# All loaded arrays laid by partition in DRAM, and the second attention's query product in plain fp32

## The chip, the cores and the metric

The kernel runs on all 8 cores of one Trainium2 chip. Each core works on 4 of 32 sequences (256 tokens of width 256) and no core talks to another. The metric is device time in microseconds of the slowest core, the median over runs of the kernel. Each core has five engines with queues of their own: TensorE (PE in the profile, with PEld for its weight loads), VectorE (DVE), ScalarE (ACT), GpSimd (POOL) and SyncE (SP), which issues the loads. They are ordered among each other by semaphores alone.

## What is computed

Two layers, each an attention and a feed-forward part with residuals:

```python
x = x + xattn0(layernorm(x), ctx)             # 16 heads, 4 key groups, RMS norm and rope on q and k
x = x + (layernorm(x) @ sum_r(factors[r])) / sqrt(8) + bias
x = x + xattn1(layernorm(x), ctx, seg_id)     # latent attention, below
x = x + ffn1(layernorm(x))                    # low-rank-modulated gated MLP, width 1024
```

The second attention projects its input to 96 numbers per token and makes queries of them:

```python
kv_c   = kv @ W_kvc                                   # 64 per key
q_c    = q @ W_dq                                     # 96 per token
q_nope = (q_c @ W_uq)   ...                           # 16 heads x 128
q_rope = (q_c @ W_qr)   ...                           # 16 heads x 64, then rope
k_nope = (kv_c @ W_uk)  ...
scores = (q_nope . k_nope + q_rope . k_rope) * scale  # masked by seg_id
```

The kernel never forms `q_nope` and `k_nope`. It folds `W_uq` and `W_uk` of each head into a matrix of 96 x 64 (the absorbed query weights), so that one product `q_c @ [W_uq W_uk^T | W_qr]` gives 64 + 64 numbers per head, and the scores are taken against `kv_c` and the rope key, 128 columns.

## The kernel before

The 256 tokens of a core are two blocks of 128 (`t` = 0, 1). Everything is fp32; weights that meet an fp32 operand often are split by hand into a high part (a copy in the type fp32r) and a low part (the rest), and `matmul3` (L108) makes three products of them: high x low, low x high, high x high.

*Loads.* SyncE issues nearly all loads at the start, in the order in which they are needed: `x`, `ctxT`, `wk_ctx`, `wk`, the table `first`, group 0 of `wq`, `wv_ctx`, `wv`, groups 1 to 3 of `wq`, four groups of `wo`, then `key_w`, `wkvc`, `late`, `wqr`, `bias` and `seg` (L271 to L297). They share one queue, q1 in the profile. Most arrays lie in DRAM as they come, and the load rearranges them (`(c p) n -> p c n`): a partition gets two or more pieces, one for each 128 rows, of 1 KB (rows of 256 numbers) or 2 KB (rows of 512, or a group of 512 columns of `wq`). A few (`mla_q`, `mla_v`, `mod_w`, `late`) are laid by partition on the host already, by `by_partition` in `layout`, and come as one run for each partition. `mla_q` and `mla_v` are issued once seven chunks and all values are projected (L299), the factors, `mod_w` and the FFN weights later still.

*First attention.* TensorE projects twelve chunks of 512 columns (`project`, keys and query groups, in the order of `CHUNKS`). For a query group, ScalarE makes the high part of its weights when it has landed (`query_high`, L517), VectorE the low part (`query_low`, L938). Then a chunk goes through squares (ScalarE, L566), mean (VectorE, L945), power (GpSimd, L351), norm (VectorE, L968), rope (VectorE, L977 to L979, and GpSimd, L359) and transposition (TensorE, L1330) into scores, softmax and values. Every engine's order is written out by hand at the end of its block; an engine waits in that order whatever else is ready. VectorE's order has the segment mask (L1035, which waits for `bias` and `seg`) between chunks 4 and 5.

*Between them*, side jobs for the second attention run in the gaps, all in the PSUM bank `n_ps`: the key weights (L1406), the latent keys (L1413, rope on VectorE and GpSimd, L389, transposed at L1420), the fold of the query weights in two halves (`fold_queries`, L1430) and of the value weights in four (`fold_values`, L1442). Each half of the query fold is copied from PSUM as a high part by ScalarE (L659) and as a low part by VectorE (L1051). The rope columns `wqr` are loaded into a tile of their own, and split likewise (L655, L1046).

*Second attention.* For each token block `compress` (L1475) gives the 96 numbers per token in PSUM; ScalarE copies the high part (L670), VectorE the low part (L1056). `queries2` (L1478) then makes four heads at a time, 512 columns, as a `matmul3`: four calls for each token block, eight in all, at L111 to L113. Each is followed by a copy (`nope`, ScalarE L678), a rope (VectorE L1068 to L1070, GpSimd L396), transpositions (L1501) and a copy (L686) into the scores (L1513, L1517).

Of the kernel before, what the change touches and what calls it, by code (L numbers as in the profile page):

```python
# [82 lines left out]
job_ready wkr_done kv_act kv_rope kv_add kvT_done wqahi_done wqalo_done wn_done mask_done dve_step  # L83
qc_ready0 qc_ready1 qchi_done0 qchi_done1 qclo_done0 qclo_done1
# [31 lines left out]
def program(nc, dram):  # L116
    with ExitStack() as ctx:  # L117
# [43 lines left out]
        wqa_hi = wqah_arena("wqa_hi", 0, [QC, H, P], F32R)  # L161
        wqa_lo = wqa_arena("wqa_lo", 0, [QC, H, P], F32R)
# [4 lines left out]
        wn, wqr_raw = wn_arena("wn", 0, [P, H // 2, D]), wn_arena("wqr_raw", 0, [QC, H, R])  # L167
# [62 lines left out]
        qcT_hi, qcT_lo = sb("qcT_hi", [QC, TT, P], F32R), sb("qcT_lo", [QC, TT, P], F32R)  # L230
# [39 lines left out]
        def _(sp):  # L270
            def weights(dst, src, sem):  # L271
                sp.dma_start(dst, dram[src].rearrange("(c p) n -> p c n", p=P)).then_inc(sem, 16)

            sp.dma_start(xres[:], dram["x"].rearrange("(t p) d -> p t d", p=P)).then_inc(s["x_in"], 16)
# [45 lines left out]
            sp.dma_start(wd_raw[:], dram["w_downT"].rearrange("(f p) n -> p f n", p=P)).then_inc(s["wd_in"], 16)  # L320
# [191 lines left out]
        def _(act):  # L512
# [140 lines left out]
            def rope_query_weights():  # L653
                act.wait_ge(s["wqr_in"], 16)
                act.activation(wqa_hi[:, :, KC:], wqr_raw[:], ACT.Copy).then_inc(s["wqahi_done"], 1)  # L655

            def query_fold(k):
                act.wait_ge(s["job_ready"], 4 + k)
                act.activation(wqa_hi[:, HH * k:HH * (k + 1), 0:KC], n_ps[0:QC, :].rearrange("p (h c) -> p h c", h=HH), ACT.Copy  # L659
                               ).then_inc(s["wqahi_done"], 1)  # L660

            def value_fold(k):
                act.wait_ge(s["job_ready"], 6 + k)

# [110 lines left out]
            rope_query_weights()  # L775
# [49 lines left out]
            compressed_high(0)  # L825
# [21 lines left out]
            compressed_high(1)  # L847
# [51 lines left out]
        def _(dve):  # L899
# [144 lines left out]
            def rope_query_weights():  # L1044
                dve.wait_ge(s["wqahi_done"], 1)
# [129 lines left out]
            rope_query_weights()  # L1175
# [9 lines left out]
            query_fold(0)  # L1185
# [5 lines left out]
            query_fold(1)  # L1191
# [25 lines left out]
            compressed_low(0)  # L1217
# [15 lines left out]
            compressed_low(1)  # L1233
# [45 lines left out]
        def _(pe):  # L1279
# [53 lines left out]
            def transpose_x(layer, t):  # L1333
# [5 lines left out]
                if layer == 3:  # L1339
                    pe.wait_ge(of("qclo_done", 1) if t == 0 else of("ha_done", 0), 1)  # L1340
# [82 lines left out]
            def fold_queries(k):  # L1423
                pe.wait_ge(s["mla_q_in"], 16)
                if k:
                    pe.wait_ge(s["wqalo_done"], 2)
                else:
                    pe.wait_ge(s["kvT_done"], 1)
                for h in range(HH):
                    last = pe.matmul(n_ps[0:QC, h * KC:(h + 1) * KC], wuqT[:, HH * k + h], wukT[:, HH * k + h], start=True, stop=True)  # L1430
                last.then_inc(s["job_ready"], 1)

            def fold_values(k):
# [3 lines left out]
                else:  # L1437
                    pe.wait_ge(s["wqalo_done"], 3)
# [426 lines left out]
def layout(inputs):  # L1865

    a = {}
    for n in ("wq", "wk", "wv", "wo", "wk_ctx", "wv_ctx"):
        a[n] = inputs["L0_xattn_" + n]
    a["factors"], a["ffn_bias"] = inputs["L0_ffn_factors"], inputs["L0_ffn_bias"]  # L1870
    w = {n: np.asarray(inputs["L1_xattn_W_" + n]) for n in ("kvc", "dq", "uq", "qr", "uk", "kr", "uv", "o")}
    def by_partition(x):

        return x.reshape(-1, P, x.shape[1]).transpose(1, 0, 2).reshape(P, -1)

    f = {n: np.asarray(inputs["L1_ffn_" + n]) for n in ("ln1_w", "ln2_w", "Wq", "Wk", "Wv", "Wo", "A", "B", "W_in_base", "W_up_base", "W_down")}
# [8 lines left out]
             key_w=np.concatenate([w["kvc"].T, w["kr"]], 1), wkvc=w["kvc"], wqr=w["qr"],  # L1885
# [3 lines left out]
             wb=f["B"], w_inT=f["W_in_base"].T, w_upT=f["W_up_base"].T, w_downT=f["W_down"].T)  # L1889
# [4 lines left out]
    return [dict(shared, in_x=np.ascontiguousarray(x[k]), in_ctxT=np.ascontiguousarray(ctx[k].T),  # L1894
# [11 lines left out]
```

## Time and profile before

| | |
|---|---|
| median of 3 runs | 178.21 us (178.2 to 179.89) |
| the profiled execution, its own time | 178.04 us |
| span of its slowest core (6) | 176.2 us |
| spans of cores 0 to 7 | 172.6, 175.7, 175.6, 173.1, 175.6, 174.1, 176.2, 174.1 us |
| busy share of the span on core 6 | PE 86%, PEld 66%, DVE 59%, ACT 56%, POOL 51% |
| moved by DMA | 19.03 MB in 10608 packets |

The span runs from a core's first to its last instruction; the time of the execution has 1.84 us around it. The profile's page and the rows below are those of core 6, where not said otherwise. Busy shares are averages over stages with different limits: the first 35 us are loads and projections, from 60 us on the loads are few.

### The profile page before, as it was taken

To read this page: it belongs to the slowest core of one execution; us is meant where nothing else is said; L and a number is where in the kernel's file an instruction comes from. 1 tells how busy PE (TensorE), PEld (TensorE's weight loads), DVE (VectorE), ACT (ScalarE), POOL (GpSimd) and SP (SyncE) were. 2 spreads that over 40 slices of the span, in tenths; PEclk is the share of its full clock that TensorE was granted. 3 is DMA by queue.
4 is the path that set the end of the run, shared out by engine and by line. 5 is a ranking of instruction groups with operands and counts; after the bars stand their busy time and mean duration, and the time that the engine had idled before them with its cause. 6 is when DMAs were issued, how large, how long until landed. Compare 5 with 4: busy or idle time off the path is not lost. (4 is left out here: it accounts for less than half of the span.)

```text
span 176.2 us, 3262 instructions; the slowest of 8 cores (172.6 to 176.2 us)
## 1 busy us (share of the span) xinstructions
PE 151.2 (86%) x1090; PEld 116.4 (66%) x1090; DVE 104.3 (59%) x230; ACT 98.8 (56%) x309; POOL 90.1 (51%) x96
## 2 busy tenths in 40 slices
PE   0376977797998999999989986998999989978993
PEld 0123554484986976999868754776877767766892
DVE  1634679899679654525415479149656532869760
ACT  2126593799597588566426673444772467336320
POOL 1243346765798939777406997549443560052000
PEclk9999999999999999999999999999999999999999
DMA  5799999319982111249854000000000000000010
GB/s 153 207 241 265 326 304 254 100 33 372 279 331 87 55 45 59 60 138 306 334 118 165 4 2 0 4 2 0 4 0 0 4 0 0 4 0 0 0 33 32
DMA packets 10608, 19.03 MB, mean 108 GB/s; under 512 B 1040, under 2 KB 7376, under 8 KB 10208
## 3 DMA queue, kind: packets, MB, share of 16 engines
q1 hardware_dynamic: 10448, 18.76, 34.5%
q8 instruction: 9, 0.15, 0.3%
q10 hardware_dynamic: 144, 0.07, 0.1%
q14 instruction: 7, 0.06, 0.1%
HBM read 18.56 MB, written 0.26 MB: 107 GB/s over the span
## 5 line engine op out<-in xcount | busy, mean ns | idle before, releaser
L372 POOL TENSOR_TENSOR prob<-prob,s_inv 128x512 f32<-128x512 f32 x16 | 17.1, 1066 | 22.2 <-DVE s_inv L1012 19.6
L351 POOL TENSOR_TENSOR rs<-ms,minus_half 128x4 f32<-128x4 f32 x12 | 14.1, 1178 | 10.5 <-DVE ms L945 10.0
L359 POOL TENSOR_TENSOR qr<-qc,qs 128x512 f32<-128x512 f32 x10 | 12.7, 1269 | 6.9 <-DVE qs L979 6.9
L615 ACT ACTIVATE probT<-t_ps 128x512 f32<-128x512 f32 x16 | 9.5, 596 | 11.0 <-PE t_ps L1371 10.9
L1397 PE MATMUL out_ps<-wo,att 128*128 128x256 f32 x64 | 15.2, 381 | 0.0
L566 ACT ACTIVATE sq<-q_ps 128x128 f32<-128x128 f32 x48 | 12.6, 283 | 3.9 <-PE q_ps L113 3.5
L1397 PEld LDWEIGHTS out_ps<-wo,att 128*128 128x128 f32 x64 | 11.5, 190 | 1.6 <-issue 0.4
L602 ACT ACTIVATE prob<-s_ps,s_bias 128x128 f32<-128x128 f32 x32 | 11.3, 376 | 1.2 <-DVE s_bias L987 1.1
L396 POOL TENSOR_TENSOR qf<-qc,qs 128x256 f32<-128x256 f32 x8 | 6.0, 752 | 10.8 <-DVE qs L1070 10.8
L1371 PE MATMUL t_ps<-ident,prob 128*128 128x128 f32 x64 | 9.9, 277 | 1.9 <-POOL prob L372 1.9
L566 ACT ACTIVATION_READ_ACCUMULATOR sq<-q_ps 128x1 f32 x48 | 10.3, 215 | 0.0
L415 POOL TENSOR_TENSOR wg_lo<-wg_raw,wg_hi 128x512 fp32r<-128x512 f32 x8 | 10.2, 1271 | 0.0
L977 DVE TENSOR_TENSOR qc<-qn,cos_w 128x512 f32<-128x512 f32 x10 | 9.3, 932 | 0.9 <-POOL qr L359 0.9
L379 POOL TENSOR_TENSOR fsum<-fsum,fac 128x512 f32<-128x512 f32 x7 | 9.0, 1285 | 1.7 <-DMA fac<-in_factors 1.7
L1371 PEld LDWEIGHTS t_ps<-ident,prob 128*128 128x128 f32 x64 | 7.4, 140 | 3.6 <-POOL prob L372 2.3
L968 DVE TENSOR_TENSOR qn<-q_ps,rs 128x512 f32<-128x512 f32 x12 | 8.2, 685 | 2.5 <-POOL rs L351 1.5
L111 PE MATMUL q_ps<-wq_hi,xT_lo 128*128 128x512 f32 x16 | 7.4, 462 | 2.5 <-DVE wq_lo L938 1.4
L609 ACT ACTIVATE prob<-sq 128x512 f32<-128x512 f32 x8 | 5.0, 631 | 7.0 <-DVE sq L1004 6.9
L1358 PE MATMUL s_ps<-keysT,qT 128*128 128x128 f32 x64 | 8.5, 276 | 0.2 <-ACT prob L602 0.2
L1358 PEld LDWEIGHTS s_ps<-keysT,qT 128*128 128x128 f32 x64 | 8.1, 191 | 0.7 <-issue 0.4
L1010 DVE TENSOR_REDUCE s_sum<-prob 128x8 f32<-128x512 f32 x8 | 5.5, 685 | 5.0 <-ACT prob L609 5.0
L1383 PE MATMUL o_ps<-probT,vals 128*128 128x256 f32 x32 | 8.4, 385 | 0.0
(244 smaller groups left out, 427.8 us busy)
## 6 DMA issues: line engine op xcount, KB each, us to landing
mla_v<-in_mla_v SPq DMA_DIRECT2D x1, 2560.0 KB, 15.0
wq_raw<-in_wq SPq DMA_DIRECT2D x4, 512.0 KB, 15.0
wo<-in_wo SPq DMA_DIRECT2D x4, 512.0 KB, 16.3
fac<-in_factors SPq DMA_DIRECT2D x7, 256.0 KB, 2.7
mla_q<-in_mla_q SPq DMA_DIRECT2D x1, 1280.0 KB, 7.1
mod_w<-in_mod_w SPq DMA_DIRECT2D x1, 1024.0 KB, 8.3
wg_raw<-in_w_upT SPq DMA_DIRECT2D x1, 1024.0 KB, 10.3
wg_raw<-in_w_inT SPq DMA_DIRECT2D x1, 1024.0 KB, 12.4
```

The costliest lines, as they stand in the source:

```text
L351: pool.tensor_tensor(rs[:, j % 2], ms[:, j % 2], minus_half[:, 0:G], ALU.pow).then_inc(s["rs_done"], 1)
L359: pool.tensor_tensor(qr[:, n % 2], qc[:], qs[:], ALU.add).then_inc(s["radd_done"], 1)
L372: pool.tensor_tensor(p, p, along(s_inv[:, v % 2, 0:blocks], 2, 512 // blocks), ALU.mult).then_inc(s["pn_done"], 1)
L379: pool.tensor_tensor(fsum[:], fsum[:], fac[:, r % 2], ALU.add).then_inc(s["fadd_done"], 1)
L415: pool.tensor_tensor(wg_lo[:, row, cols], wg_raw[:, row, cols], wg_hi[:, row, cols].bitcast(F32), ALU.subtract).then_inc(s["wglo_done"], 1)
L566: last = act.activation(sq[:, g], q_ps[j % 2][:, g * HD:(g + 1) * HD], ACT.Square, accum_out=ss[:, j % 2, g:g + 1])
L602: last = act.activation(prob[:, b, k * P:(k + 1) * P], s_ps[:, k * P:(k + 1) * P], ACT.Exp, bias=s_bias[:, b, k:k + 1], accum_out=s_sum[:, ...
L615: act.activation(probT[:, v % 2], t_ps[:], ACT.Copy).then_inc(s["pt_done"], 1)
L977: dve.tensor_tensor(qc[:], qn[:, j % 2], along(cos_w[:, k], 1, G), ALU.mult)
L1358: pe.matmul(s_ps[:, k * P:(k + 1) * P], qT[:, b, q, 2 * h:2 * h + 2].rearrange("p h t -> p (h t)"), keysT[:, SPT * t + q, g], start=k == 0 ...
L1371: last = pe.transpose(t_ps[:, k * P:(k + 1) * P], prob[:, v % 2, k * P:(k + 1) * P], ident[:])
L1397: last = pe.matmul(out_ps[:, t * D:(t + 1) * D], att0[:, u % 2, h], wo[:, g * HPG + h], start=g == 0 and h == 0, stop=g == G - 1 and h == ...
```

## The change

Two parts. First, the host lays every loaded array by partition, and SyncE loads it with a plain copy of one run for each partition; the order of the loads and their semaphores stay. A group of `wq` and of `wo` is an array of its own. Second, the absorbed query weights and the compressed query are no longer split: `wqa` is one plain fp32 tile, into whose rope columns `wqr` lands directly, in pieces of 64 numbers; VectorE's low parts (L1046, L1051 twice, L1056 twice) and ScalarE's copy of the rope columns (L655) go, and each `queries2` is one plain fp32 product. The waits on VectorE's low parts become waits on ScalarE's copies, and `queries2` waits for `wqr` itself.

```diff
-        wqa_hi = wqah_arena("wqa_hi", 0, [QC, H, P], F32R)
-        wqa_lo = wqa_arena("wqa_lo", 0, [QC, H, P], F32R)
+        wqa = wqah_arena("wqa", 0, [QC, H, P])
...
-        qcT_hi, qcT_lo = sb("qcT_hi", [QC, TT, P], F32R), sb("qcT_lo", [QC, TT, P], F32R)
+        qcT = sb("qcT", [QC, TT, P])
...
+            def rows(dst, src, sem):
+
+                sp.dma_start(dst.rearrange("p c n -> p (c n)"), src).then_inc(sem, 16)
+
             def weights(dst, src, sem):
-                sp.dma_start(dst, dram[src].rearrange("(c p) n -> p c n", p=P)).then_inc(sem, 16)
-
-            sp.dma_start(xres[:], dram["x"].rearrange("(t p) d -> p t d", p=P)).then_inc(s["x_in"], 16)
+                rows(dst, dram[src], sem)
+
+            weights(xres[:], "x", s["x_in"])
...
-                sp.dma_start(wq_raw[:, g], dram["wq"][:, g * QW:(g + 1) * QW].rearrange("(c p) n -> p c n", p=P)
-                             ).then_inc(s[f"wq_in{g}"], 16)
+                rows(wq_raw[:, g], dram["wq"][g], s[f"wq_in{g}"])
...
-                sp.dma_start(wo[:, g * HPG:(g + 1) * HPG],
-                             dram["wo"][g * QW:(g + 1) * QW, :].rearrange("(h p) n -> p h n", p=P)).then_inc(s[f"wo_in{g}"], 16)
+                rows(wo[:, g * HPG:(g + 1) * HPG], dram["wo"][g], s[f"wo_in{g}"])
...
-            weights(wkv[:, :, 0:KC], "wkvc", s["late_in"])
+            sp.dma_start(wkv[:, :, 0:KC], dram["wkvc"].rearrange("p (c n) -> p c n", c=CK)).then_inc(s["late_in"], 16)
...
-            sp.dma_start(wqr_raw[:], dram["wqr"].rearrange("k (h r) -> k h r", h=H)).then_inc(s["wqr_in"], 16)
+            sp.dma_start(wqa[:, :, KC:], dram["wqr"].rearrange("k (h r) -> k h r", h=H)).then_inc(s["wqr_in"], 16)
...
-                dst = fsum[:] if r == 0 else fac[:, r % 2]
-                sp.dma_start(dst, dram["factors"][r].rearrange("(c p) n -> p c n", p=P)).then_inc(s[f"fac_in{r % 2}"], 16)
+                rows(fsum[:] if r == 0 else fac[:, r % 2], dram["factors"][r], s[f"fac_in{r % 2}"])
...
-            sp.dma_start(wd_raw[:], dram["w_downT"].rearrange("(f p) n -> p f n", p=P)).then_inc(s["wd_in"], 16)
+            weights(wd_raw[:], "w_downT", s["wd_in"])
...
-            def rope_query_weights():
-                act.wait_ge(s["wqr_in"], 16)
-                act.activation(wqa_hi[:, :, KC:], wqr_raw[:], ACT.Copy).then_inc(s["wqahi_done"], 1)
...
-                dve.tensor_tensor(wqa_lo[:, :, KC:], wqr_raw[:], wqa_hi[:, :, KC:].bitcast(F32), ALU.subtract
-                                  ).then_inc(s["wqalo_done"], 1)
...
-                dve.tensor_tensor(qcT_lo[:, t], n_half(t)[0:QC, 0:P], qcT_hi[:, t].bitcast(F32), ALU.subtract).then_inc(of("qclo_done", t), 1)
...
                 if k:
-                    pe.wait_ge(s["wqalo_done"], 2)
+                    pe.wait_ge(s["wqa_done"], 1)
...
-                    pe.wait_ge(s["wqalo_done"], 3)
+                    pe.wait_ge(s["wqa_done"], 2)
...
-                pe.wait_ge(of("qclo_done", t), 1)
-                pe.wait_ge(s["wqalo_done"], 3)
+                pe.wait_ge(of("qcT_done", t), 1)
+                pe.wait_ge(s["wqa_done"], 2)
+                pe.wait_ge(s["wqr_in"], 16)
...
-                matmul3(pe, q_ps[b], (qcT_hi[:, t], qcT_lo[:, t]), (wqa_hi[:, heads].rearrange("p h n -> p (h n)"),
-                                                                   wqa_lo[:, heads].rearrange("p h n -> p (h n)")), True, True
-                        ).then_inc(s["q2_ready"], 1)
+                pe.matmul(q_ps[b], qcT[:, t], wqa[:, heads].rearrange("p h n -> p (h n)"), start=True, stop=True).then_inc(s["q2_ready"], 1)
...
+    a["wq"] = np.stack([by_partition(x0["wq"][:, g * QW:(g + 1) * QW]) for g in range(G)])
+    a["wo"] = np.stack([by_partition(x0["wo"][g * QW:(g + 1) * QW]) for g in range(G)])
```

## Rows read from the trace of the kernel before

**Rows 1.** Span and granted clock of two cores.

```profile
core 0: 172.6 us, clock 1.000
...
core 6: 176.2 us, clock 0.998
```

**Rows 2.** Timeline of core 6: start us, us, engine, line, operation [idle before <-releaser].

```profile
14.62 1.06 ACT L517 ACTIVATE wq_hi<-wq_raw 128x1024 fp32r<-128x1024 f32 x1 [3.12 <-DMA wq_raw<-in_wq]
...
20.82 1.06 ACT L517 ACTIVATE wq_hi<-wq_raw 128x1024 fp32r<-128x1024 f32 x1 [1.50 <-DMA wq_raw<-in_wq]
...
21.91 1.23 DVE L938 TENSOR_TENSOR wq_lo<-wq_raw,wq_hi 128x1024 fp32r<-128x1024 f32 x1 [0.73 <-ACT wq_hi L517]
```

**Rows 3.** Timeline of core 0, the same lines.

```profile
12.05 1.06 ACT L517 ACTIVATE wq_hi<-wq_raw 128x1024 fp32r<-128x1024 f32 x1 [1.06 <-DMA wq_raw<-in_wq]
...
16.48 1.06 ACT L517 ACTIVATE wq_hi<-wq_raw 128x1024 fp32r<-128x1024 f32 x1
...
18.23 1.22 DVE L938 TENSOR_TENSOR wq_lo<-wq_raw,wq_hi 128x1024 fp32r<-128x1024 f32 x1
```

**Rows 4.** Windows of core 6; last: PE clock, DMA share, GB/s.

```profile
5.00:10.00 5.00, 2.57 (x6) 1.31 (x7) 2.19 (x7) 0.77 (x2) 1.24 (x2) 1.00 0.89 246
10.00:15.00 5.00, 3.80 (x9) 1.49 (x8) 2.40 (x4) 1.44 (x2) 2.99 (x6) 1.00 0.93 237
15.00:20.00 5.00, 3.66 (x9) 1.78 (x10) 2.81 (x5) 3.90 (x18) 2.03 (x2) 1.00 0.95 295
40.00:45.00 5.00, 3.90 (x21) 2.60 (x20) 3.94 (x11) 4.21 (x22) 3.23 (x3) 1.00 1.06 363
```

**Rows 5.** Windows of core 0.

```profile
10.00:15.00 5.00, 4.48 (x11) 2.17 (x10) 3.71 (x6) 3.70 (x15) 4.15 (x7) 1.00 1.04 387
35.00:40.00 5.00, 4.23 (x19) 2.56 (x17) 5.00 (x12) 4.91 (x24) 3.12 (x3) 1.00 1.04 430
```

**Rows 6.** DMA queue of the loads: packets, MB, share of 16 engines' span.

```profile
q1 hardware_dynamic: 10448, 18.76, 34.5%
```

**Rows 7.** Timeline of core 6, the segment mask.

```profile
35.26 0.20 DVE L1035 CAST seg<-seg_i 128x2 f32<-128x2 int32 x1 [0.34 <-DMA seg_i<-in_seg]
```

**Rows 8.** Timeline of core 6, low parts of the query weights.

```profile
40.15 1.21 DVE L1046 TENSOR_TENSOR wqa_lo<-wqr_raw,wqa_hi 96x1024 fp32r<-96x1024 f32 x1
...
41.28 0.68 DVE L968 TENSOR_TENSOR qn<-q_ps,rs 128x512 f32<-128x512 f32 x1
...
42.50 1.58 POOL L389 TENSOR_TENSOR kv<-kv2c,kv2s 128x128 f32<-128x128 f32 x1 [1.77 <-DVE kv2s L1030]
...
44.22 0.41 PE L1420 MATMUL n_ps<-ident,kv 128*128 128x128 f32 x2 [0.53 <-POOL kv L389]
...
55.11 0.68 DVE L1051 TENSOR_TENSOR wqa_lo<-n_ps,wqa_hi 96x512 fp32r<-96x512 f32 x1
...
55.94 1.08 PE L1442 MATMUL n_ps<-mla_v 128*64 128x256 f32 x8 [0.63 <-DVE wqa_lo L1051]
```

**Rows 9.** Timeline of core 6, compressed query and query products.

```profile
90.78 0.29 DVE L1056 TENSOR_TENSOR qcT_lo<-n_ps,qcT_hi 96x128 fp32r<-96x128 f32 x1 [2.15 <-ACT qcT_hi L670]
...
91.82 0.58 PE L111 MATMUL q_ps<-wqa_hi,qcT_lo 96*128 96x512 f32 x1
...
92.24 0.39 PE L112 MATMUL q_ps<-wqa_lo,qcT_hi 96*128 96x512 f32 x1
...
92.47 0.40 PE L113 MATMUL q_ps<-wqa_hi,qcT_hi 96*128 96x512 f32 x1
...
100.20 0.10 PEld L1513 LDWEIGHTS s_ps<-seg_mask,ident_b 128*128 128x128 bf16 x1 [0.43 <-ACT q2T L686]
```

**Rows 10.** Timeline of core 6, plain fp32 products of 512 columns.

```profile
16.34 1.96 PE L1309 MATMUL s_ps<-wvc,cT 128*128 128x512 f32 x4 [1.58 <-DMA wvc<-in_wv_ctx]
...
18.13 1.88 PE L1309 MATMUL o_ps<-wvc,cT 128*128 128x512 f32 x4
```

**Rows 11.** Waits of core 6: us in total, times, longest us.

```profile
POOL fsum L379 <- DMA fac<-in_factors: 1.7, 2, 1.3
```

More of the change, by code:

```diff
@@ L82 @@
 fadd_done f_ready0 f_ready1 bias_done0 bias_done1
-job_ready wkr_done kv_act kv_rope kv_add kvT_done wqahi_done wqalo_done wn_done mask_done dve_step
-qc_ready0 qc_ready1 qchi_done0 qchi_done1 qclo_done0 qclo_done1
+job_ready wkr_done kv_act kv_rope kv_add kvT_done wqa_done wn_done mask_done dve_step
+qc_ready0 qc_ready1 qcT_done0 qcT_done1
 q2_ready nope_done rope2_done add2_done tr2_ready q2t_done at_done
@@ L166, in program @@
         wn_arena = arena("wn_arena", H // 2 * D)
[L167 removed]
+        wn = wn_arena("wn", 0, [P, H // 2, D])
         late = sb("late", [P, sum(LATE.values())])
@@ L651, in keys2T_out, with compressed @@
                 act.activation(keysT2[:], n_ps[:, 0:TOK], ACT.Copy).then_inc(s["kvT_done"], 1)
-            def rope_query_weights():
-                act.wait_ge(s["wqr_in"], 16)
-                act.activation(wqa_hi[:, :, KC:], wqr_raw[:], ACT.Copy).then_inc(s["wqahi_done"], 1)
             def query_fold(k):
                 act.wait_ge(s["job_ready"], 4 + k)
-                act.activation(wqa_hi[:, HH * k:HH * (k + 1), 0:KC], n_ps[0:QC, :].rearrange("p (h c) -> p h c", h=HH), ACT.Copy
-                               ).then_inc(s["wqahi_done"], 1)
+                act.activation(wqa[:, HH * k:HH * (k + 1), 0:KC], n_ps[0:QC, :].rearrange("p (h c) -> p h c", h=HH), ACT.Copy
+                               ).then_inc(s["wqa_done"], 1)
             def value_fold(k):
                 act.wait_ge(s["job_ready"], 6 + k)
-                act.wait_ge(s["wqalo_done"], 1)
                 act.activation(wn[:, 2 * k:2 * k + 2], n_ps[:].rearrange("p (g d) -> p g d", g=2), ACT.Copy).then_inc(s["wn_done"], 1)
-            def compressed_high(t):
+            def compressed(t):
                 act.wait_ge(of("qc_ready", t), 1)
-                act.activation(qcT_hi[:, t], n_half(t)[0:QC, 0:P], ACT.Copy).then_inc(of("qchi_done", t), 1)
+                act.activation(qcT[:, t], n_half(t)[0:QC, 0:P], ACT.Copy).then_inc(of("qcT_done", t), 1)
             def nope(i):
@@ L824, in _ @@
             x_high(2, 0)
-            compressed_high(0)
+            compressed(0)
             nope(0)
@@ L846, in _ @@
             attention_out(8)
-            compressed_high(1)
+            compressed(1)
             nope(4)
@@ L1339, in transpose_x @@
                 if layer == 3:
-                    pe.wait_ge(of("qclo_done", 1) if t == 0 else of("ha_done", 0), 1)
+                    pe.wait_ge(of("qcT_done", 1) if t == 0 else of("ha_done", 0), 1)
                 pe.wait_ge(of("xn_done", t) if layer < 3 else of("yh_done", t), layer + 1 if layer < 3 else 1)
@@ L1446, in fold_g @@
             def fold_g():
-                pe.wait_ge(of("qclo_done", 0), 1)
+                pe.wait_ge(of("qcT_done", 0), 1)
                 pe.wait_ge(s["mod_in"], 16)
@@ L1867, in layout @@
     a = {}
[L1868 to L1871, printed above, removed]
     def by_partition(x):
         return x.reshape(-1, P, x.shape[1]).transpose(1, 0, 2).reshape(P, -1)
+    x0 = {n: np.asarray(inputs["L0_xattn_" + n]) for n in ("wq", "wk", "wv", "wo", "wk_ctx", "wv_ctx")}
+    for n in ("wk", "wv", "wk_ctx", "wv_ctx"):
+        a[n] = by_partition(x0[n])
+    a["wq"] = np.stack([by_partition(x0["wq"][:, g * QW:(g + 1) * QW]) for g in range(G)])
+    a["wo"] = np.stack([by_partition(x0["wo"][g * QW:(g + 1) * QW]) for g in range(G)])
+    a["factors"], a["ffn_bias"] = np.stack([by_partition(x) for x in np.asarray(inputs["L0_ffn_factors"])]), inputs["L0_ffn_bias"]
+    w = {n: np.asarray(inputs["L1_xattn_W_" + n]) for n in ("kvc", "dq", "uq", "qr", "uk", "kr", "uv", "o")}
     f = {n: np.asarray(inputs["L1_ffn_" + n]) for n in ("ln1_w", "ln2_w", "Wq", "Wk", "Wv", "Wo", "A", "B", "W_in_base", "W_up_base", "W_down")}
@@ L1884, in layout @@
              late=np.concatenate([late[n] for n in LATE], 1),
-             key_w=np.concatenate([w["kvc"].T, w["kr"]], 1), wkvc=w["kvc"], wqr=w["qr"],
+             key_w=np.concatenate([w["kvc"].T, w["kr"]], 1), wkvc=by_partition(w["kvc"]), wqr=w["qr"],
              mla_q=np.concatenate([by_partition(w["uq"].T), by_partition(w["uk"].T)], 1),
@@ L1888, in layout @@
              mod_w=np.concatenate([by_partition(x) for x in (f["Wq"].T, f["Wk"].T, f["Wo"], f["Wv"])], 1),
-             wb=f["B"], w_inT=f["W_in_base"].T, w_upT=f["W_up_base"].T, w_downT=f["W_down"].T)
+             wb=f["B"], w_inT=by_partition(f["W_in_base"].T), w_upT=by_partition(f["W_up_base"].T),
+             w_downT=by_partition(f["W_down"].T))
     shared = {"in_" + k: np.ascontiguousarray(v) for k, v in a.items()}
```

16 lines of the change are left out of this document (1 added, 15 removed).

## Prediction

> **What bounds the kernel now.** I read the cores first. The time is that of the slowest core, 6, with a span of 176.2 us; core 0 does the same work in 172.6 us [rows 1]. Both run the same program, so the 3.6 us between them is a measurement that the profile makes for free: what differs between them? The reader is to see two stretches of the timeline, those of the casts (L517, ScalarE) and of the low parts (L938, VectorE) of the query weights. On core 6 the casts of groups 0 and 1 start at 14.62 and 20.82 us, each after idle time that a load of `wq` ends (3.12 and 1.50 us). On core 0 they start at 12.05 and 16.48, and the second waits for nothing [rows 2, 3]. The low part of group 1 follows at 21.91 on core 6 and at 18.23 on core 0: 3.68 us apart. The spans are 3.6 apart at the end, so whatever core 6 loses by 21.9 us it never wins back, and it loses nothing after. The first 21 us of the kernel are set by the landing of loads on core 6, and a microsecond there is a microsecond of the result.
>
> The windows say why. From 5 to 20 us core 6 moves 246, 237 and 295 GB/s at a DMA share of 0.89 to 0.95: the queue is nearly always busy and yet slow. The same core moves 363 GB/s from 40 to 45 us, when `mla_q` and `mla_v` come in rows of 10 and 20 KB for each partition [rows 4]. Core 0 moves 387 GB/s from 10 to 15 us, with the same pieces of 2 KB as core 6, and 430 GB/s on the large rows [rows 5].
>
> After about 60 us the order of TensorE's work sets the end: there what counts is whether an instruction is added to its queue.
>
> **The change, part by part.** *The loads.* Every array that came as rows of 1 or 2 KB now lies so that each partition's share is one run: 2 KB for `x`, `ctxT` and a factor, 4 KB for `wk`, `wv`, `wk_ctx`, `wv_ctx`, a group of `wq` and a group of `wo`, 8 KB for the three FFN weights. Bytes, order and semaphores stay. What the pace becomes no row shows; bound it from both sides. Below: the pace stays, 0 us, since core 0 does 387 GB/s with small pieces and so the pieces need not be the limit. A loss from longer runs is excluded: the longest runs are the fastest stretches on both cores. Above: core 6's mean of 5 to 20 us, (246+237+295)/3 = 259 GB/s, rises to its 363; the 15.8 us from 5 to 20.82 then shrink by 15.8 x (1 - 259/363) = 4.5 us. I take half way, 311 GB/s, because 4 KB is between the pieces of the two rows: 15.8 x (1 - 259/311) = 2.6 us. The first 5 us I leave as they are. Up to 3.7 us such a gain is passed on whole, as core 0 shows: it met nothing else on its way [rows 2, 3]. What is late next at core 0's pace is ScalarE, which works without a pause through its second cast at 16.48.
>
> I weigh one rule of the Trainium skill here, page "DMA: Bandwidth & Descriptors", section "Why small descriptors are slow (HBM only)": beside the cycles for its bytes (32 to a cycle) a packet costs some 3 cycles that do not depend on its size. A piece of 4 KB then takes 131 cycles where two of 2 KB take 134, 2% less; over the 15.8 us an estimate by that page is 0.4 us, and the sum below would be 178.0. The rows on core 6, 237 against 363 GB/s, speak for more than that, core 0's 387 for that or less.
>
> *The table `wqr`.* It now lands straight in `wqa[:, :, 64:]`: 96 partitions x 16 heads = 1536 pieces of 256 bytes instead of 96 rows of 4 KB. Its 0.39 MB took about 1.3 us at 311 GB/s; no row has such pieces alone. Below: no extra, the price goes by bytes. Above: each piece costs as much as the mean packet of the queue, 0.345 x 176.2 x 16 / 10448 = 0.093 us on one of 16 engines [rows 6], so 96 pieces per engine are 8.9 us, 7.6 us extra. With the change nothing needs `wqr` before the first `queries2` (91.82 us) [rows 9], but `bias` and `seg` are queued behind it on SP, and VectorE waits for `seg` at 35.26 us, 0.34 us [rows 7]; its next norm waits behind. The stream from 5 to 33 us shortens by 28 x (1 - 259/311) = 4.7 us and VectorE comes 2.6 us earlier, so 2.1 us extra are free. I take 1 us, as most of the price should go by bytes: nothing.
>
> *What VectorE no longer does.* The low part of the rope columns (1.21 us at 40.15) stands ahead of the norm at 41.28 on VectorE. That norm could start when GpSimd's power is ready, some 0.5 us earlier; the sum on GpSimd (42.50) and TensorE's transposition, which waits 0.53 us for it at 44.22, come earlier by as much: 0.5. The low part of the second fold (0.68 us at 55.11) holds TensorE at 55.94 for 0.63 us; now it waits only for ScalarE's copy, and then soon for GpSimd's rope sum, so I count 0.3 of it [rows 8]. Together 0.8; I take 0.7. Bounds: 0, if GpSimd's chain fills both, and 1.21 + 0.68 = 1.9. The other two low parts go at no gain: the one at 90.78 (0.29 us) ends while TensorE still projects, until 91.82 [rows 9], and the first fold's, and those of the second pass, lie likewise beside TensorE's own work. ScalarE's copy of the rope columns goes beside TensorE's work too. If that cover were gone they would be worth 0.3 us each.
>
> *What TensorE does more.* Each of eight `queries2` was three products in split form, 0.23 us apart [rows 9]: 0.70 us. It is now one product in plain fp32, which this trace lists as two multiplications. Two such products of 512 columns (4 multiplications) start at 16.34 and the next two at 18.13 [rows 10]: (18.13 - 16.34)/2 = 0.90 us each. That is 0.2 us more, and less hides it, because from 60 us on TensorE is the queue that everything else follows. The fourth is hidden: TensorE stands for scalar copies at 100.20 anyway (0.43 us on its weight load) [rows 9], and the sixth is by a like wait for the probabilities. Six on the path: 6 x 0.19 = 1.1 us. Bounds: 0 (all in gaps) and 8 x (0.98 - 0.70) = 2.2 us, with 1.96/2 = 0.98 for a product with its tail. A gain is excluded, since the two multiplications alone take longer than the three before.
>
> *The other loads* are counted at nothing. Of them only the factors are waited for, 1.7 us in two waits of GpSimd [rows 11], which adds them up ahead of the FFN and beside TensorE's queue; if that cover were gone, up to these 1.7 us would be won.
>
> **Sum**, against the profiled execution's own 178.04 us (span 176.2 and 1.84 around it; the median of the runs shown is 178.21, 0.1% more): 178.04 - 2.6 - 0.7 + 1.1 = 175.8 us.
>
> **The rivals.**
> *The pace stays* (the pieces were never the limit; cores share something and one of them loses). For it: core 0's 387 GB/s with pieces of 2 KB. Against it: both cores are at their fastest on large rows. Then the front gains nothing: 178.04 - 0.7 + 1.1 = 178.4 us. The page's 2% is of this kind.
> *The pace reaches that of the large rows.* For it: 363 and 430 GB/s in the same execution. Against: those runs are 10 and 20 KB. The load gives 4.5 us; core 0's pace (3.7) is passed by 0.8, which its own wait of 1.06 us for group 0 at 12.05 allows [rows 3]. VectorE's 1.2 and only 0.6 for TensorE make the rest: 178.04 - 4.5 - 1.2 + 0.6 = 172.9 us.
> *The small pieces of `wqr` hold `seg`.* Place: VectorE's segment mask, at 35.26 now. Price: up to 7.6 us extra. Beyond 2.1 us it eats the front's gain, and from 4.4 us extra the kernel is slower than before. At the full price `seg` lands at 35.26 + 7.6 - 4.7 = 38.2, 2.9 us later than now: 178.04 + 2.9 - 0.7 + 1.1 = 181.3 us. For it: VectorE waits for `seg` already, so there is no slack at all today. Against: the price per piece is taken from packets that average 1.8 KB. The Trainium skill's page "DMA: Bandwidth & Descriptors", section "Specifications", speaks for this rival: it asks for at least 512 bytes for the full rate and says that below this a read-modify-write is done; no run shown here has that alone.
>
> **How the numbers follow.** Forecast 0.50, pace stays 0.25, full pace 0.15, `seg` held 0.10. The forecast's own range is 174.4 to 177.2 (front 1.5 to 3.7, the rest +-0.3). The whole range, 172.6 to 179.0, takes in the full pace and the unchanged pace and leaves out the far end of the last rival. About 1% (1.8 us) is what a measurement of this kernel tells from no change. Faster by more than that (under 176.4): the full pace, and 0.41 of the forecast's 0.50, 0.56. Within 1%: 0.09 of the forecast, 0.24 of the unchanged pace and 0.01 of `seg`: 0.34. Slower: 0.09 of `seg`, 0.01 of the unchanged pace: 0.10.
>
> **What would show it.** In the profile after: 5 to 20 us near 310 GB/s on the slowest core, its second cast at L517's query weights near 18 us, cores closer together; eight `queries2` of two multiplications about 0.9 us apart; `seg` not waited for longer than now; TensorE's waits at 44.22 and 55.94 gone. I am wrong if the casts start where they do now (first rival), if VectorE stands for `seg` for over a microsecond (third), or if TensorE's stretch from the first `queries2` to the last grows by clearly more or less than 1.1 us.

## The result, and the profile after

| | before | after |
|---|---|---|
| median of 6 runs each | 178.92 us (178.20 to 179.89) | 176.87 us (175.88 to 193.64) |
| ratio after / before, 95% interval | | 0.988 [0.983, 0.993] |
| profiled execution, its own time | 178.04 us | 177.53 us |
| span of its slowest core | 176.2 us (core 6) | 175.6 us (core 5) |
| spans of its cores | 172.6 to 176.2 us | 172.5 to 175.6 us |

In some runs of nearly every kernel here, as in that of 193.64 us, some cores lose their clock for long; such runs are left out of all ratios, and such cores out of all stretches below.

The ratio times the 178.04 us of the sum is 175.9 us, the forecast 175.8. The sum agrees better than its terms do. The same stretches, read from the starts of single instructions in the timelines of the two slowest cores (core 6 before, core 5 after):

| stretch on the slowest core | before | after | difference | forecast |
|---|---|---|---|---|
| start to the low part of query group 1 | 21.91 us [rows 2] | 20.45 | -1.5 | -2.6 |
| to the sixth norm on VectorE | 16.5 | 16.5 | 0.0 | 0 |
| to the seventh score maximum on VectorE | 38.2 | 37.2 | -1.0 | -0.7 |
| to the first copy behind `queries2` | 16.3 | 16.4 | +0.2 | +1.1 with the next |
| to the last copy behind `queries2` | 27.2 | 28.0 | +0.8 | |
| to the end of the span | 56.1 | 57.0 | +0.9 | 0 |

The differences sum to -0.6 us, as the spans do (176.2 and 175.6). The last row is no work of the change: core 5 has a lower granted clock there, core 1 has not. On cores that keep their clock the end, from the last layer norm's output on VectorE, takes 34.8 to 34.9 us before and 34.5 after; this difference lies behind VectorE's last addition (2.9 us to the end of the span on core 0 before, 2.6 on core 1 after), and its cause stays open.

The marks of before that no group shows, on core 6: the sixth norm and the seventh maximum (timeline), and the copies behind `queries2` (the view of one line).

```profile
38.40 0.69 DVE L968 TENSOR_TENSOR qn<-q_ps,rs 128x512 f32<-128x512 f32 x1 [0.23 <-POOL rs L351]
...
76.63 0.69 DVE L987 TENSOR_REDUCE s_bias<-s_ps 128x4 f32<-128x512 f32 x1 [1.39 <-PE s_ps L1361]
```

```profile
L678 ACT ACTIVATE qf<-q_ps x8: 375/383/384, 92.9 to 120.1; 128x256 f32<-128x256 f32 x8
```

After, the cores (answers to rows 1) and the queue's share on core 5 (rows 6):

```profile
core 1: 172.5 us, clock 1.000
...
core 5: 175.6 us, clock 0.981
core 6: 173.7 us, clock 0.990
```

```profile
q1 hardware_dynamic: 6896, 18.76, 37.1%
```

A third fewer packets than before, and yet the time that they took did not shrink (34.5% on core 6 before, and on core 5 too).

After, windows of core 5 (answers to rows 4; the last three columns are granted clock, DMA share and GB/s):

```profile
5.00:10.00 5.00, 3.32 (x7) 1.54 (x8) 1.98 (x6) 1.18 (x3) 0.99 (x2) 1.00 0.89 272
10.00:15.00 5.00, 3.54 (x9) 1.37 (x7) 2.16 (x4) 1.24 (x2) 2.61 (x6) 1.00 0.98 310
15.00:20.00 5.00, 4.21 (x6) 1.89 (x7) 3.45 (x6) 4.90 (x20) 2.03 (x2) 0.66 0.99 338
...
154.00:158.00 4.00, 3.09 (x22) 2.47 (x19) 2.74 (x6) 2.15 (x4) 2.78 (x3) 0.71 0.00 0
158.00:162.00 4.00, 3.75 (x47) 2.65 (x46) 2.72 (x5) 1.32 (x4) 0.54 (x1) 0.87 0.00 0
```

The pace from 5 to 20 us is (272+310+338)/3 = 307 GB/s, where the forecast put 311. It gave 1.5 us and not 2.6 on this core, as its timeline shows (answers to rows 2, 7 and 8):

```profile
14.40 1.06 ACT L517 ACTIVATE wq_hi<-wq_raw 128x1024 fp32r<-128x1024 f32 x1 [3.76 <-DMA wq_raw<-in_wq]
...
15.79 3.61 PE L1283 MATMUL s_ps<-wvc,cT 128*128 128x512 f32 x4 [1.99 <-DMA wvc<-in_wv_ctx]
...
17.18 11.31 SPq L297 DMA_DIRECT2D bias<-in_ffn_bias  x1
...
18.55 1.07 ACT L517 ACTIVATE wq_hi<-wq_raw 128x1024 fp32r<-128x1024 f32 x1
...
20.45 1.22 DVE L931 TENSOR_TENSOR wq_lo<-wq_raw,wq_hi 128x1024 fp32r<-128x1024 f32 x1
...
28.53 0.43 SPq L298 DMA_DIRECT2D seg_i<-in_seg  x1
...
33.37 0.63 DVE L1028 CAST seg<-seg_i 128x2 f32<-128x2 int32 x1
...
36.94 0.69 DVE L961 TENSOR_TENSOR qn<-q_ps,rs 128x512 f32<-128x512 f32 x1 [0.23 <-POOL rs L351]
...
39.30 0.69 DVE L961 TENSOR_TENSOR qn<-q_ps,rs 128x512 f32<-128x512 f32 x1 [0.53 <-POOL rs L351]
...
40.53 0.46 POOL L389 TENSOR_TENSOR kv<-kv2c,kv2s 128x128 f32<-128x128 f32 x1 [1.26 <-DVE kv2s L1023]
...
41.55 0.38 PE L1394 MATMUL n_ps<-ident,kv 128*128 128x128 f32 x2
...
52.67 1.08 PE L1416 MATMUL n_ps<-mla_v 128*64 128x256 f32 x8
...
53.63 1.28 POOL L379 TENSOR_TENSOR fsum<-fsum,fac 128x512 f32<-128x512 f32 x1 [3.04 <-DMA fac<-in_factors]
...
74.18 0.69 DVE L980 TENSOR_REDUCE s_bias<-s_ps 128x4 f32<-128x512 f32 x1 [1.38 <-PE s_ps L1335]
```

The reader sees: group 0 landed hardly sooner than on core 6 before (first cast at 14.40, 14.62 before), although the windows ahead of it have a higher pace. The second cast (18.55) waits for no load any more, where it stood 1.50 us on core 6 before; the 4.15 us between the two casts, 6.20 before, are ScalarE's own work. TensorE stood 1.99 us for `wvc`, and the granted clock of the window from 15 to 20 us is 0.66 of full speed (0.50, the lower of its two levels, 1.2 GHz, from 16 to 18 us). VectorE takes `seg` up without a wait. TensorE's transposition (41.55) and its value fold (52.67) stand without the waits of rows 8. And a wait has grown: GpSimd's first factor sum stood 3.04 us for its load, before 1.10 at most (core 2). On core 3 of the same execution it stood 0.27:

```profile
49.88 1.48 POOL L379 TENSOR_TENSOR fsum<-fsum,fac 128x512 f32<-128x512 f32 x1 [0.27 <-DMA fac<-in_factors]
```

`queries2` after, from the view of its line and of the copies behind it (rows 9):

```profile
L1464 PE MATMUL q_ps<-wqa,qcT x16: 590/592/595, 89.6 to 118.0; 96*128 96x512 f32 x16
...
L672 ACT ACTIVATE qf<-q_ps x8: 375/384/385, 90.6 to 118.6; 128x256 f32<-128x256 f32 x8
```

### The profile page after: what moved, and what is told of

Its sections match the earlier page's. It is cut to its first block and busy times, and to the rows that moved or that the text cites. A ratio compares the mean times of both kernels' runs of the same rounds, so it can differ in the third digit from the quotient of the medians.

```text
span 175.6 us, 3238 instructions; the slowest of 8 cores (172.5 to 175.6 us)
## 1 busy us (share of the span) xinstructions
PE 155.4 (89%) x1082; PEld 116.6 (66%) x1082; DVE 101.7 (58%) x225; ACT 97.7 (56%) x308; POOL 88.9 (51%) x96
## 5 line engine op out<-in xcount | busy, mean ns | idle before, releaser
L1047 DVE TENSOR_TENSOR qc<-q_ps,late 128x256 f32<-128x256 f32 x8 | 3.4, 424 | 13.3 <-ACT qf L672 13.3
```

## The experiments

Each kernel is one edit of the kernel before or of the kernel after, the last one two. The table has what was measured; the stretches are again differences of starts in the timelines, over the cores of the profiled execution. "Max" is the stretch from the sixth norm to the seventh score maximum, "query" from there to the last copy behind `queries2`.

| run | ratio to before [95%] | first cast of `wq`, us | max, us | query, us |
|---|---|---|---|---|
| before | 1 | 12.05 to 12.57 and 14.50 to 14.94 | 37.54 to 38.25 | 43.5 |
| after | 0.988 [0.983, 0.993] | 12.87 to 14.40 | 36.44 to 37.24 | 44.4 |
| e_loads | 0.989 [0.984, 0.994] | 12.84 to 13.94 | 37.53 to 38.23 | 43.5 |
| e_fp32 | 0.998 [0.994, 1.002] | 12.39 to 12.82 and 14.12 to 14.77 | 36.43 to 36.98 | 44.4 |
| e_low_kept | 0.994 [0.991, 0.998] | 13.02 to 14.42 | 37.53 to 38.25 | 44.4 |
| e_pieces | 0.991 [0.987, 0.994] | 13.22 to 14.21 | 36.43 to 36.98 | 44.4 |
| e_wq_groups | 0.992 [0.989, 0.995] | 13.11 to 14.83 | 37.53 to 38.25 | 43.5 (core 5: 43.8) |
| e_wqr_rows | none; 176.32 us profiled | 12.81 to 13.95 | 36.43 to 37.44 | 44.4 |
| e_factors_late | 0.992 [0.988, 0.996] | 12.65 to 15.66 | 36.43 to 36.45 | 45.5 |
| e_split_late | 0.996 [0.992, 1.000] | 13.17 to 14.38 | 37.96 to 38.59 | 43.5 |
| e_split_factors | 1.005 [1.001, 1.009] | 13.06 to 13.84 | 37.95 to 37.99 | 44.7 to 46.3 |
| e_gap | 0.982 [0.979, 0.986] | 12.98 to 14.43 | 36.46 to 37.03 | 43.5 |
| e_factors_two | 0.984 [0.980, 0.988] | 12.69 to 13.91 (4 cores) | 36.44 | 44.4 |
| e_gap_factors | 0.976 [0.972, 0.980] | 13.13 to 14.66 (6 cores) | 36.43 to 36.46 | 43.5 |

**The two halves alone, and VectorE's share.** e_loads is the kernel before with the new loads (and `wqr` in its own tile); e_fp32 is the kernel after with the old loads.

```diff
 e_loads, against before
-                sp.dma_start(dst, dram[src].rearrange("(c p) n -> p c n", p=P)).then_inc(sem, 16)
+                rows(dst, dram[src], sem)
...
 e_fp32, against after
-                rows(dst, dram[src], sem)
+                sp.dma_start(dst, dram[src].rearrange("(c p) n -> p c n", p=P)).then_inc(sem, 16)
...
```

> Loads alone: every array by partition as in the kernel after, the split query weights and three products of before. Theory on record: the front's 2.6 us, ratio to before 0.985 (some 176.2 us). By the profile after, where the slowest core has its second low part of the query weights at 20.45 us for 21.91, only 1.5 us: 0.992. Rival, the pace of loads stays: 1.000, and the four late cores again 3 us behind the others at their second cast.

> Plain fp32 alone: loads as rows of 1 and 2 KB as before, wqr straight into wqa, no low parts, one product per queries2. Theory on record: -0.7 (VectorE) and +1.1 (TensorE), ratio 1.002. Rival 1: VectorE's low parts held more than a wait of 0.5 and one of 0.3; the stretch from the seventh to the tenth norm shrinks by 2 us as it does in the profile after, and the ratio is 0.994. Rival 2: VectorE's part is worth nothing, ratio 1.006 by TensorE's 1.1 us alone.

e_low_kept is the kernel after with VectorE's five low parts computed although nobody reads them, and waited for where they were:

```diff
+                dve.tensor_tensor(wqa_lo[part], n_ps[0:QC, :].rearrange("p (h c) -> p h c", h=HH), wqa[part], ALU.subtract
+                                  ).then_inc(s["wqalo_done"], 1)
...
-                    pe.wait_ge(s["wqa_done"], 1)
+                    pe.wait_ge(s["wqalo_done"], 2)
```

> The kernel after with VectorE's five low parts kept as work that nobody reads, at their old places and with TensorE's old waits for them. Theory on record: their absence is worth 0.7 us, so ratio to before 0.992 where the kernel after has 0.988. Rival: it is worth 2 us or more (the stretch from the seventh to the tenth norm), 0.999. Other rival: nothing, as the waits for factors fill what they free: 0.988.

The loads alone give 0.989, the arithmetic alone 0.998, whose interval holds 1. So the change's gain is the loads'. The arithmetic's two sides nearly cancel: "max" shrinks by 37.54 - 36.43 = 1.1 us at least, and is back at 37.53 with the low parts kept; "query" grows by 44.4 - 43.5 = 0.9. The ratio of e_low_kept says the same, 0.006 x 178.9 = 1.1 us, but its interval overlaps that of the kernel after, so it is the stretch that shows it. Of the expectations for e_low_kept only 0.992 lies in the interval, but VectorE's share is more than the 0.7 us on record.

**What in the loads.** e_pieces is the kernel after with the front's loads cut into the pieces of before, 1 and 2 KB; each group of `wq` stays one stretch of DRAM.

```diff
-                rows(wq_raw[:, g], dram["wq"][g], s[f"wq_in{g}"])
+                sp.dma_start(wq_raw[:, g], dram["wq"][g].rearrange("(c p) n -> p c n", p=P)).then_inc(s[f"wq_in{g}"], 16)
```

> The kernel after with the front's loads (x, ctxT, wk, wv, wk_ctx, wv_ctx, the groups of wq) cut into the pieces of before, 1 and 2 KB, each group of wq one stretch of DRAM; all other loads as after. Theory (the length of a piece sets the pace of the first 20 us): the pace falls back, the late cores' second cast is near 20.5 us again, ratio to before 0.998 (what is left without the front). Rival: it is the columns of wq, strided in DRAM, or the later loads that matter: ratio 0.988 as in the kernel after.

My theory fell: 0.991, and no core stands apart. The length of the pieces is not what set the pace. So the next run made one edit of the kernel before, the place of `wq` in DRAM:

```diff
-                             dram["wq"][:, g * QW:(g + 1) * QW].rearrange("(c p) n -> p c n", p=P)).then_inc(s[f"wq_in{g}"], 16)
+                             dram["wq"][g].rearrange("(c p) n -> p c n", p=P)).then_inc(s[f"wq_in{g}"], 16)
...
+    a["wq"] = np.stack([np.asarray(a["wq"])[:, g * QW:(g + 1) * QW] for g in range(G)])
```

> The kernel before with one edit: each group of wq is an array of its own in DRAM, one stretch of 512 KB where before its rows of 2 KB lay 8 KB apart; the load still takes pieces of 2 KB, and everything else is as before. Theory, after the run with the pieces: it was the stride of wq that parted the cores, so the second casts of all cores start between 17.7 and 18.9 us and the ratio is 0.989, as with all loads by partition. Rival: it was the loads that come later (wo, factors), and the cores part as before, some at 12.3 and some at 14.7 us for the first cast of wq: 1.000.

0.992: this one array gives most of what all loads give (0.989; the intervals overlap). The windows from 10 to 15 us of all eight cores show how. Core 7 before (core 6 is in [rows 4]), then cores 6 and 7 of e_wq_groups:

```profile
10.00:15.00 5.00, 3.42 (x11) 1.86 (x10) 3.58 (x6) 3.61 (x14) 3.93 (x6) 1.00 1.05 381
...
10.00:15.00 5.00, 4.22 (x9) 1.80 (x7) 2.16 (x4) 2.01 (x2) 2.25 (x6) 1.00 0.96 298
...
10.00:15.00 5.00, 4.33 (x8) 1.97 (x7) 2.44 (x5) 2.26 (x4) 2.97 (x6) 1.00 1.00 316
```

All cores (GB/s):

| | cores 0, 1 | 2, 3 | 4, 5 | 6, 7 |
|---|---|---|---|---|
| before | 387 + 246 = 633 | 224 + 389 = 613 | 252 + 386 = 638 | 237 + 381 = 618 |
| e_fp32 | 232 + 390 = 622 | 395 + 229 = 624 | 224 + 378 = 602 | 234 + 373 = 607 |
| e_wq_groups | 329 + 290 = 619 | 302 + 291 = 593 | 313 + 300 = 613 | 298 + 316 = 614 |
| after | 334 + 291 = 625 | 312 + 308 = 620 | 327 + 310 = 637 | 316 + 304 = 620 |

The sums of the pairs are nearly the same in all four kernels. With `wq` in columns (rows of 2 KB, 8 KB apart) one core of each pair takes 60 to 63% of it, and which one changes from execution to execution: in two runs of the kernel before, cores 0 and 1 had spans of 176.7 and 173.6 us, and of 173.5 and 176.5. With each group whole they share it nearly evenly. The time is that of the slowest core, so an even share is a gain though the chip moves no more in this window: the mean of the eight first casts is 13.49 us before and 13.41 after, and what the late cores win the early ones lose. From 15 to 20 us the chip does move more: the eight cores together 2105 GB/s before and 2106 in e_fp32, 2697 in e_wq_groups and 2703 after. That window has the other groups of `wq` in it, and the mean of the second casts moves from 18.59 to 18.07 us. So the stride costs twice, by the share and by the pace; what each is worth alone no run here tells. The Trainium skill agrees that pairs share: page "HBM Reference", section "Specifications (TRN2)", gives two cores one domain of memory with about 716 GB/s; the sums here are 593 to 638 over 5 us. Why the stride parts the two cores is not shown. Nor is the pace all that makes a cast late: in e_factors_late, with every load by partition, cores 0 and 1 started their first cast at 15.34 and 15.66 us, the others by 13.70, and these two moved 301 and 292 GB/s from 10 to 15 us like the rest.

**The small pieces of `wqr`.** They were replaced by 96 rows of 4 KB and a copy by ScalarE.

```diff
-            sp.dma_start(wqa[:, :, KC:], dram["wqr"].rearrange("k (h r) -> k h r", h=H)).then_inc(s["wqr_in"], 16)
+            sp.dma_start(wqr_raw[:], dram["wqr"].rearrange("k (h r) -> k h r", h=H)).then_inc(s["wqr_in"], 16)
...
+                act.activation(wqa[:, :, KC:], wqr_raw[:], ACT.Copy).then_inc(s["wqrc_done"], 1)
```

> The kernel after with wqr landing in 96 rows of 4 KB in a tile of its own and copied by ScalarE into wqa. Theory: in the profile after the 1536 small pieces slow the queue between 25 and 30 us (203 GB/s at a DMA share of 1) but nobody waits for what is behind them, so the ratio stays 0.988 and only the window from 25 to 30 us changes, to some 300 GB/s. Rival on record (the pieces hold bias and seg, and what comes later): under 0.983.

It has no ratio; its profiled execution took 176.32 us and its stretches are those of after. The expected 300 GB/s did not come: the mean of the eight cores from 25 to 30 us is 217 GB/s, with the small pieces 205, because the loads run out in this window either way (from 30 to 32 us no core of either kernel moves over 68 GB/s). By these means the pieces cost 12 x 5 us = 0.06 MB, 0.2 us at the 340 GB/s of 20 to 25 us; by the landing of `seg` behind them, 31.9 us against 31.4 in the mean of the eight cores, 0.5 us. What they hold is SyncE: its issue of `bias` behind them stands for 11.31 us (the row at 17.18 above); with rows of 4 KB it takes 1.43 and `seg` is issued at 18.47, not 28.53 (core 5 of e_wqr_rows, timeline):

```profile
16.99 1.43 SPq L297 DMA_DIRECT2D bias<-in_ffn_bias  x1
18.47 1.05 SPq L298 DMA_DIRECT2D seg_i<-in_seg  x1
```

In the kernel after `seg` lands 4.2 us after its issue at 28.53, at 32.7 us (core 5, DMA issues, last number: us to landing), and VectorE takes it up at 33.37: 0.6 us to spare. On core 6 nothing is to spare: `seg` lands at 27.57 + 4.8 = 32.4 us, and VectorE takes it up at 32.40.

```profile
seg_i<-in_seg SPq DMA_DIRECT2D x1, 1.0 KB, 4.2
```

**The wait for the factors.** e_factors_late moves each of GpSimd's seven sums one place back in its order; e_factors_two only the first two.

```diff
 e_factors_two
-            factor(1)
             rope_add(8)
             normalize(2, 4)
             chunk_rms(10)
-            factor(2)
+            factor(1)
             rope_add(9)
             normalize(3, 4)
+            factor(2)
             chunk_rms(11)
```

> The kernel after with GpSimd's seven factor sums each one place later in its order (the first behind the sum of chunk 8 and a normalization). Theory: in the profile after, the first of these sums stands 3.0 us on the slowest core for its load and holds the rope sum of chunk 8, TensorE and all behind it; one place later it stands for under 0.5 us and 1 to 2 us come back: ratio to before 0.977 to 0.982. Rival: what waits next is mla_v or the softmax's own chain, and the ratio stays at 0.988.

> The kernel after with only the first two factor sums moved: the first behind the power of chunk 10, the second behind the fourth normalization; the other five stand where they stood, so that the last one ends near 75 us and not at 78.5 as when all seven moved. Theory: the stretch from the sixth norm to the seventh maximum is 36.45 us on every core, the stretch from the first layer norm to the second is 6.4 us as after (7.5 with all seven moved), and up to 0.8 us come back on the slowest core: ratio 0.984. Rival: the loads of the later factors, each issued when a sum is done, come late in turn, and it is no better than after, 0.988.

Both take the wait away: "max" is 36.44 us on every core. With all seven moved the microsecond is given back later: "query" is 45.5. The last sum now stands ahead of the first layer norm's power on GpSimd (core 3 of e_factors_late):

```profile
77.26 1.27 POOL L379 TENSOR_TENSOR fsum<-fsum,fac 128x512 f32<-128x512 f32 x1
78.48 0.56 POOL L344 TENSOR_TENSOR rstd<-var,minus_half 128x1 f32<-128x1 f32 x1
```

With two moved nothing is given back, and the ratio is 0.984. It rests on two runs, and beside the 0.988 of after the intervals overlap; the stretches tell the two apart, the ratio alone does not.

**TensorE's three products back, without VectorE's waits.** ScalarE still copies the fold in fp32; VectorE makes the high and the low part from SBUF, four heads at a time. e_split_late puts the first three pairs among the last score maxima and the fourth behind the second layer norm (69.8 to 88.4 us on core 3), e_split_factors does so with all sums moved, e_gap puts them into VectorE's gap behind the second layer norm:

```diff
+                dve.tensor_copy(wqa_hi[:, part], wqa[:, part]).then_inc(s["wqahi_done"], 1)
+                dve.wait_ge(s["wqahi_done"], k + 1)
+                dve.tensor_tensor(wqa_lo[:, part], wqa[:, part], wqa_hi[:, part].bitcast(F32), ALU.subtract
...
 e_gap, VectorE's order
             norm_x(2, 0)
+            split_queries2(0)
+            split_queries2(1)
+            compressed_low(0)
+            split_queries2(2)
+            split_queries2(3)
             rope2(0)
```

> The kernel after with three products for each queries2 again, but the parts of the absorbed weights made on VectorE from SBUF, four heads at a time, in gaps between 69 and 86 us, so that neither TensorE's folds nor the norms wait for them. Theory: it keeps VectorE's gain and gives back TensorE's 0.85 us (the stretch from the first to the last queries2 copy, 28.0 us after and 27.2 before): ratio 0.983. Rival: VectorE's eight added operations, 3.9 us, push the softmax or the layer norm at 75 to 90 us, and the ratio is 0.988 or above.

> As the run with the late split, and GpSimd's factor sums one place later besides. Theory: the two gains add up; without the wait for the factors the stretch from the sixth norm to the seventh maximum is 36.45 us on every core where it is up to 37.24 after, and with TensorE's 0.85 us the ratio is 0.979. Rival: the sums, now up to 77 us, get in the way of the normalizations there, and it is no better than the late split alone.

> The late split in another place: all four pieces on VectorE between the second layer norm's output and the first rope of the queries, where it stands idle for 4.85 us in the profile after (84.4 to 89.2 us) and GpSimd does nothing either, so that a high and a low part take 0.41 and 0.69 us as they did there, not 1.0 and 1.64. Theory: TensorE's 0.85 us come back and nothing is pushed: ratio 0.983. Rival: the first products wait for the pieces (two pieces and a low part end at about 86.9 us, the first product starts at 87.75) or the ropes behind them do, and it stays at 0.988.

The same instructions cost twice as much in e_split_late as in e_gap. Core 3, grouped by line (busy time, mean ns), e_split_late first, then e_gap:

```profile
L1044 DVE TENSOR_TENSOR wqa_lo<-wqa,wqa_hi 96x512 fp32r<-96x512 f32 x4 | 5.6, 1405 | 0.1
...
L1042 DVE CAST wqa_hi<-wqa 96x512 fp32r<-96x512 f32 x4 | 3.2, 802 | 0.0
```

```profile
L1044 DVE TENSOR_TENSOR wqa_lo<-wqa,wqa_hi 96x512 fp32r<-96x512 f32 x4 | 2.7, 687 | 0.1
...
L1042 DVE CAST wqa_hi<-wqa 96x512 fp32r<-96x512 f32 x4 | 1.7, 414 | 0.0
```

From 69 to 77 us GpSimd adds and normalizes without a pause, and the instructions of both engines take longer: the first three low parts 1.64 to 1.65 us and the fourth, with GpSimd at rest, 0.69; GpSimd's sums 1.45 and normalizations 1.48 us where they take 1.27 and 1.04 in the kernel after. e_split_late, core 3:

```profile
70.48 1.45 POOL L380 TENSOR_TENSOR fsum<-fsum,fac 128x512 f32<-128x512 f32 x1
...
70.84 1.64 DVE L1044 TENSOR_TENSOR wqa_lo<-wqa,wqa_hi 96x512 fp32r<-96x512 f32 x1
...
71.90 1.48 POOL L373 TENSOR_TENSOR prob<-prob,s_inv 128x512 f32<-128x512 f32 x1
...
87.69 0.69 DVE L1044 TENSOR_TENSOR wqa_lo<-wqa,wqa_hi 96x512 fp32r<-96x512 f32 x1
```

"Max" grows to 38 us and eats the gain. In e_split_factors, with all sums moved besides, the two expected gains do not add up; the losses do: "max" is 38 us, and the last sum stands ahead of the first layer norm's power as in e_factors_late. TensorE then stands 2.31 us for that norm, and on cores 1, 4 and 6 its granted clock is 0.50 for a while behind it: "query" is 46.3 us there and 44.7 to 44.8 on the others, and the ratio 1.005. In the gap GpSimd has nothing to do, "max" stays and "query" is back at 43.5: 0.982.

**Both repairs.**

> Both repairs in one kernel: the late split in VectorE's gap at 84 to 89 us, and the first two factor sums later. Theory: they lie in different stages and add up, 0.9824 and 0.984 each against 0.988 for the kernel after: ratio 0.978 to 0.980. Rival: the second repair moves only time that the other cores' clock or loads set anyway, and it is no better than the late split alone, 0.982.

They add up, as far as the intervals tell: 0.976 [0.972, 0.980], against 0.988 [0.983, 0.993] of the kernel after. This version keeps the loads and VectorE's share of the change, drops its plain product, and is faster than both kernels.

## Why the prediction was right, and where its steps were not

The time and the direction came out, and that the sum is so close is in part luck. Alone, the loads are worth 2.0 us (0.989) where 2.6 were forecast, and the arithmetic, which was to cost 0.4 us, comes out at 0.998, 0.4 us the other way, with an interval that holds 1: two misses that nearly cancel, as far as these intervals tell.

- *The front's pace.* Right in size (307 for 311 GB/s), wrong in its reason. I took half way "because 4 KB is between the pieces of the two rows"; e_pieces has pieces of 1 and 2 KB and a gain that its interval does not tell from the whole one. That half way was the right size is luck. The trace of before already had the reason in it: I compared core 6 with core 0, and never core 6 with core 7, whose 381 GB/s is the other part of the same 618. The first rival ("cores share something and one of them loses") named the mechanism, but drew from it that nothing would change. By the rule of the Trainium skill that the forecast weighed (page "DMA: Bandwidth & Descriptors", section "Why small descriptors are slow (HBM only)") half as many packets were to give 2%, 0.4 us of the front; between pieces of 1 and 2 KB and of 2 and 4 KB these intervals tell no difference, which does not speak against so small a one.
- *What the pace is worth.* 2.6 us forecast, 1.5 on the slowest core of the profiled execution, whose group 0 landed hardly sooner and whose ScalarE set the rest; on core 6 itself its second low part came at 19.40, 2.5 us earlier. The four early cores came 0.8 to 1.7 us later (18.23 to 19.94 on core 0): the even share takes from them. The ratio of the loads alone, 0.989, is 2.0 us.
- *VectorE's low parts.* 0.7 forecast, at least 1.1 measured. The first part was as described: from the sixth to the seventh norm 41.28 - 38.40 = 2.88 us became 39.30 - 36.94 = 2.36, 0.5 less. What I left out is GpSimd's own instruction behind it: the sum at 42.50 took 1.58 us before [rows 8] and takes 0.46 now, as on every core after.
- *TensorE's product.* 1.1 forecast, 1.0 measured (0.2 + 0.8). Each product costs 0.16 us more, not 0.19, on six of eight. Hidden are the fourth, as said, and the seventh, not the sixth: the step from the sixth copy to the seventh is 2.36 us before and 2.37 after.
- *The other loads "at nothing".* Wrong. The cover that I named for the factors was TensorE's queue; but GpSimd holds a rope sum behind the factor sum. The sooner VectorE and TensorE come, the longer GpSimd stands for a load that did not get sooner: up to 3.04 us, and "max" is 37.24 where it is 36.44 with the two sums moved. The load let GpSimd go at 53.52 us on core 6 before and at 53.63 on core 5 after. That is 0.8 us of the gain, taken out again on the slowest core.
- *The rivals.* The pace did not reach that of the large rows. `seg` was not waited for, but with 0.6 us to spare on core 5 and nothing on core 6; the price of the pieces, which I bounded by 7.6 us, is 0.2 to 0.5 us of the queue, and what they truly hold is SyncE's issues. The Trainium skill's page "DMA: Bandwidth & Descriptors", section "Specifications", has pieces under 512 bytes pay for a read-modify-write; these of 256 bytes cost the 0.2 to 0.5 us above and no more.

## What to carry to other kernels

Before a slow load is put down to its pieces, compare the cores two by two: where one of a pair has 60% of a sum that stays the same from kernel to kernel, an even split is a gain by itself, and the place of the array in DRAM is the first thing to try; whether the chip then moves more besides, as here from 15 to 20 us, the next windows show. An instruction that is taken away from VectorE is worth its own time and what it holds up on GpSimd, and one that is put there is cheap only where GpSimd rests. When work comes earlier, list the loads that do not, and who is queued behind the engine that waits for them.

## What the runs showed of the hardware that was not expected

- The pairs: 593 to 638 GB/s for two cores from 10 to 15 us, whoever has it, with one at 373 to 395 while `wq` lies in columns.
- VectorE and GpSimd lengthen each other's instructions: 1.64 us for 0.69 on VectorE, 1.58 for 0.46 on GpSimd. The Trainium skill, page "SBUF — State Buffer", section "Who interferes with whom", has the two engines share a pair of ports that one of them locks for a whole instruction; the rows above agree for VectorE's instructions with two operands in SBUF.
- TensorE's clock behind a short wait: in the profiled execution after, TensorE stood 0.91 or 0.92 us for a normalization at 153 to 155 us on all eight cores. On four of them (core 5 among them, with 0.71 from 154 to 158 us) the granted clock then fell to 0.50, the lower of its two levels, 1.2 GHz, for some 3 us; on the other four it stayed at 1.00, 2.4 GHz. From the last layer norm's output to the end of the span the four took 35.6 to 35.8 us and the others 34.5. In 13 of the 14 profiled executions some core has this fall, so the end of the slowest core is 1.2 us of chance as far as these runs tell, more than most edits of this study are worth. What decides it was not tried.
